# Output projection and first FFN slice in one program, and a new order of the w1 sums

**Profile.** One profiled execution on the slowest core, in us unless ns is written; L12 is line 12 of the kernel. 1 busy time (PEld: TensorE's weight loads), 2 busy tenths in 40 slices (PEclk: granted clock), 3 DMA queues, 4 the chain that ended last, 5 costly groups with the idle time before them and its releaser, 6 DMA issues.

```text
span 1062.0 us, 20834 instructions; the slowest of 8 cores (1044.8 to 1062.0 us)
## 1 busy us (share of the span) xinstructions
PE 918.6 (86%) x6324; PEld 551.0 (52%) x6324; DVE 773.1 (73%) x1347; ACT 554.6 (52%) x1127; POOL 129.7 (12%) x154
## 2 busy tenths in 40 slices
PE   2899569999997867663597999999999999999986
PEld 1444235555554323231475757768485775848532
DVE  4774247888874477776487869879797987979763
ACT  1234367878877456555474615629083562908300
POOL 3320000000000266555000000000000000000000
PEclk9999879999998888877698999999999999999988
DMA  9962777889893436445552620202021020102021
GB/s 201 255 168 85 184 252 234 256 241 264 267 234 91 162 106 209 149 142 175 218 189 80 219 60 36 66 20 81 1 81 21 25 77 20 61 1 81 2 79 40
DMA packets 61358, 136.33 MB, mean 128 GB/s; under 512 B 21954, under 2 KB 28354, under 8 KB 61252
## 3 DMA queue, kind: packets, MB, share of 16 engines
q1 hardware_dynamic: 55668, 126.52, 37.5%
q0 software_dynamic: 5584, 8.49, 5.3%
HBM read 118.31 MB, written 25.17 MB: 135 GB/s over the span
## 4 chain that ended last, share of the span: by engine, by line
PE 48%; DVE 1%; issue 1%; ACT 0%; DVEq 0%; POOLq 0%; POOL 0%; ACTq 0%
PE pA L1080 22%; PE pM L1117 20%; PE pC L1095 6%; PE pC L1106 0%; DVE apar L1295 0%; DVE Hi L1270 0%; ACT Hs L1171 0%; DVE x2re L1240 0%; DVE x4b L1246 0%; DVE H2q L1264 0%; DVE st L1227 0%; PE pC L1101 0%; PE pC L1102 0%; DVE sxB L1345 0%; DVEq L1025 0%
## 5 line engine op out<-in xcount | busy, mean ns | idle before, releaser
L1080 PE MATMUL pA<-x3w,w1r 128*128 128x258 bf16 x2048 | 259.9, 276 | 4.2 <-POOL x3w L1194 4.2
L1117 PE MATMUL pM<-B2all,H2q 128*128 128x512 fp8e4 x1024 | 227.5, 382 | 5.2 <-DVE x4b L1246 5.1
L1080 PEld LDWEIGHTS pA<-x3w,w1r 128*128 128x128 fp8e4 x2048 | 200.2, 98 | 37.6 <-issue 4.4
L1117 PEld LDWEIGHTS pM<-B2all,H2q 128*128 128x128 bf16 x1024 | 100.8, 99 | 124.7 <-issue 9.4
L465 ACT ACTIVATE Ex<-pS,negC 128x384 bf16<-128x384 f32 (+1 forms) x256 | 129.8, 568 | 38.7 <-PE pS L359 38.7
L1158 ACT CAST Ab<-pA 128x258 bf16<-128x258 f32 x256 | 94.9, 374 | 92.9 <-PE pA L1080 81.9
L1295 DVE TENSOR_REDUCE apar<-Hs 128x256 f32<-128x2048 f32 x32 | 117.4, 3670 | 7.9 <-ACT Hs L1171 6.7
L1161 ACT ACTIVATE Hs<-pA,cws 128x256 f32<-128x256 f32 x96 | 46.1, 480 | 109.6 <-DVE Hi L1270 109.6
L1171 ACT ACTIVATE Hs<-pC,cbs,mwc 128x256 f32<-128x256 f32 x160 | 91.6, 573 | 15.7 <-DVE Hi L1270 9.2
L819 PE MATMUL po<-wvs,aT 128*128 128x512 bf16 x256 | 73.9, 441 | 11.7 <-ACT aT L836 11.5
L1095 PE MATMUL pC<-Ab,diag 128*128 128x256 bf16 x480 | 79.0, 273 | 1.1 <-DVE sxB L1345 0.7
(11 more groups left out here) (137 smaller groups left out, 1254.2 us busy)
## 6 DMA issues: line engine op xcount, KB each, us to landing
wst<-w1t SPq DMA_DIRECT2D x64, 512.0 KB, 6.2
wst<-w2t SPq DMA_DIRECT2D x32, 512.0 KB, 6.3
xin<-x SPq DMA_DIRECT2D x16, 512.0 KB, 7.9
xre<-x SPq DMA_DIRECT2D x16, 512.0 KB, 4.8
x2sp<-x2f SPq DMA_DIRECT2D x16, 512.0 KB, 5.6
x2re<-w2t SPq DMA_DIRECT2D x16, 512.0 KB, 5.4
x4b<-w2t SPq DMA_DIRECT2D x16, 512.0 KB, 5.5
x2re<-x2sp SPq DMA_DIRECT2D x16, 512.0 KB, 5.1
```

Source lines behind the costliest of these rows:

```text
L1080: ins = e.matmul(pA[n % 3][:, 0:258], w1r[:, d * DH + h * 128:d * DH + (h + 1) * 128], x3w[s % 2][:, d * 260 + 1:d * 260 + 259], start=(d ...
L1117: ins = e.matmul(pM[i * 2 + ofs][:, :], H2q[sm % 2][:, h * TS + i * 128:h * TS + (i + 1) * 128], w2r[:, h * D + ofs * 512:h * D + (ofs + 1 ...
```

**Old kernel.**

| what | value |
|---|---|
| median of 3 runs | 1068.91 us (1066.28 to 1126.29) |
| profiled execution, its own time | 1063.73 us |
| its span on the slowest core | 1062.0 us |
| TensorE, VectorE, ScalarE busy | 86%, 73%, 52% |
| mean granted clock, core 6 | 0.939 |
| projection: granted clock, 400 to 420 us | 0.84 |
| first and last start of the projection's statistics (line 884) | 360.4 and 490.6 us |
| matmuls with w2 (line 1117), eight slices | 227.5 us |
| matmuls with w1 (line 1080), 256 chunks | 259.9 us |
| one maximum of 8 chunks on VectorE (line 1295) | 3.67 us |

**Computes.**

```python
x = x + _layernorm(attn(_layernorm(x)))   # 16 heads, window of 128 keys either side, ends in "@ wo + bo"
x = x + _layernorm(ffn(_layernorm(x)))
# attn: q, k, v = x @ w + b; softmax over 3 blocks of 128 keys, band |col - row| <= 128; out @ wo + bo
# ffn:
h = bit_linear(x, w1)          # act_quant per token (127 / max|x|), weights to -1, 0, 1 by mean|w|
h = depthwise_conv1d(h)        # 3 taps along the tokens, per hidden channel (4096)
h = silu(h)
return bit_linear(h, w2)       # again a scale per token: the maximum over all 4096 channels
```

**Modification.** The second program and the third become one. Buffers that were allocated twice are now views of one tile `tm`, so that loads of w2 start only when the projection is through with it; `q16`, `x3q`, `dqs` and the PSUM tile of the transposes have one buffer instead of two. The chunks of slice 0 are dealt out over the projection's turns from turn `FT` on, three per turn; three of its four maxima stand in turns 10, 13 and 16. The signs of w2 all stand in slice 1. The first four tiles go straight to `x3w` without a store and a load. In the first program the sums of w1 come five per turn from turn 16, and stand ahead of the Q, K evictions.

```diff
-        return list(range(7 + 3 * (t - 16), min(10 + 3 * (t - 16), 24)))
+        return list(range(7 + 5 * (t - 16), min(12 + 5 * (t - 16), 24)))
...
-                for G in qk_turn(t):
-                    qk_evac(G)
                 for k in sum_turn(t):
                     if act_sums(k):
                         sum_piece(k)
+                for G in qk_turn(t):
+                    qk_evac(G)
...
+    FT = 6
...
         @blk.sync
+            for i in range(3):
+                e.wait_ge(s_x2st[i], 16 * ((NT - i + 2) // 3))
+            e.wait_ge(s_xc, NT)
+            e.wait_ge(s_q16, NT)
             for k in range(HCH):
...
         @blk.tensor
+            def first_slice():
+                a_chunk(0)
+                a_chunk(1)
+                for h in range(HCH):
+                    if h + 2 < HCH:
+                        a_chunk(h + 2)
+                    conv_chunk(h)
+                    yield
+
+            first = first_slice()
+            o_transpose(0)
+            for t in range(NT + 3):
+                if t < NT:
+                    project(t)
+                if t + 1 < NT:
+                    o_transpose(t + 1)
+                if t >= FT:
+                    next(first, None)
+                if t >= 3:
+                    x3_transpose(t - 3)
+                if t >= FT:
+                    next(first, None)
+                    next(first, None)
+            for _ in first:
+                pass
+            e.wait_ge(s_y, NT)
+            a_chunk(HCH)
+            a_chunk(HCH + 1)
+            for s in range(1, NS):
...
         @blk.scalar
+            def project_norm(t):
+                e.wait_ge(s_onb, t + 1)
...
+                    ins = e.activation(out=x2f[t % 3][:, ofs * 512:(ofs + 1) * 512],
+                                       in_=pM[2 * (t % 2) + ofs][:, :], func=AF.Identity,
+                                       bias=nbA[t % 2][:, :], scale=rsA[t % 2][:, :])
...
+            o_evac(0)
+            for t in range(NT + 3):
+                if t + 1 < NT:
+                    o_evac(t + 1)
+                if t >= FT:
+                    chunks(1)
+                if t >= 3:
+                    x3_evac(t - 3)
+                if t >= FT:
+                    chunks(1)
+                if 1 <= t <= NT:
+                    centre(t - 1)
+                if t < NT:
+                    project_norm(t)
+                if t >= FT:
+                    chunks(1)
+                if 2 <= t < NT + 2:
+                    x3_scale(t - 2)
...
         @blk.vector
+            for t in range(NT + 2):
+                if t < NT:
+                    o_stats(t)
+                if 1 <= t <= NT:
+                    x2_stats(t - 1)
+                if t < NT:
+                    o_bias(t)
+                if t >= 2:
+                    x3_quant(t - 2)
+                if t == FT + 4:
+                    absmax(0, 0)
+                if t == FT + 7:
+                    absmax(0, 1)
+                if t == FT + 10:
+                    absmax(0, 2)
+            absmax_first3()
+            absmax(0, 3)
+            token_max(0)
+            token_scale(0)
+            quantise(0)
+            signs = w2_signs()
+            for s in range(1, NS):
...
                     for g in range(3):
-                        for _ in range(11):
+                        for _ in range((28, 20, 16)[g]):
                             next(signs, None)
                         absmax(s, g)
```

More of the change, by code:

```diff
@@ L678, in build_nc @@
     xhr = xh.ap().rearrange("p (t k c) -> p t k c", t=NT, k=2)
+    RA = 12
+    Ab = [sb(ffnw, f"Ab_{i}", [128, 258], BF16) for i in range(RA)]
+    Hs = sb(ffnw, "Hs", [128, HCH * TS], F32)
+    apar = sb(ffnw, "apar", [128, 4 * TS], F32)
+    amx = sb(ffnw, "amx", [128, TS], F32)
+    borow = sb(ffnw, "borow", [2, D], BF16)
+    bo2, bolo = Hs[0:2, 0:D], Hs[0:2, D:2 * D]
+    bohi = Hs[0:2, 2 * D:2 * D + D // 2].bitcast(BF16)
+    tm = sb(ffnw, "tm", [128, 11264], F32)
+    xre = [tm[:, i * D:(i + 1) * D] for i in range(3)]
@@ new lines, in build_nc @@
+    x2f = [tm[:, 3072 + i * D:3072 + (i + 1) * D] for i in range(3)]
+    xcn = [tm[:, 6144 + i * D:6144 + (i + 1) * D] for i in range(2)]
+    aT = [tm[:, 8192 + i * 512:8704 + i * 512].bitcast(BF16) for i in range(2)]
+    q16 = tm[:, 9216:9728].bitcast(I16)
+    x3q = tm[:, 9728:10240].bitcast(BF16)
+    x3st = [tm[:, 10240 + i * 512:10752 + i * 512].bitcast(BF16) for i in range(2)]
+    Hi = [tm[:, i * 512:(i + 1) * 512].bitcast(I16) for i in range(3)]
+    dgr = tm[:, 1536:1792]
+    sxB = tm[:, 1792:2048]
@@ new lines, in build_nc @@
+    t16f = [tm[:, 2048 + i * 512:2560 + i * 512].bitcast(I16) for i in range(2)]
+    x2re = [tm[:, 3072 + i * D:3072 + (i + 1) * D] for i in range(2)]
+    x4b = [tm[:, 5120 + i * D:5120 + (i + 1) * D] for i in range(2)]
+    H2q = [wvs.ap(), tm[:, 7168:11264].bitcast(BF16)]
+    wst4 = [x2re[0], x2re[1], x4b[0], x4b[1]]
+    st12 = sb(ffnw, "st12", [128, 12], F32)
+    agA = [sb(ffnw, f"agA_{i}", [128, 2], F32) for i in range(2)]
+    veA = [sb(ffnw, f"veA_{i}", [128, 1], F32) for i in range(2)]
@@ new lines, in build_nc @@
+    rsA = [sb(ffnw, f"rsA_{i}", [128, 1], F32) for i in range(2)]
+    nbA = [sb(ffnw, f"nbA_{i}", [128, 1], F32) for i in range(2)]
+    agB = [sb(ffnw, f"agB_{i}", [128, 2], F32) for i in range(3)]
+    veB = [sb(ffnw, f"veB_{i}", [128, 1], F32) for i in range(3)]
+    rsB = [sb(ffnw, f"rsB_{i}", [128, 1], F32) for i in range(3)]
+    amx1 = sb(ffnw, "amx1", [128, 1], F32)
+    qsc = sb(ffnw, "qsc", [128, 1], F32)
+    dqs = sb(ffnw, "dqs", [128, 1], F32)
+    mh4 = sb(ffnw, "mh4", [128, 1], F32)
@@ new lines, in build_nc @@
+    ones1 = sb(ffnw, "ones1", [2, 128], BF16)
+    vmx = sb(ffnw, "vmx", [128, 2], F32)
+    vrc = sb(ffnw, "vrc", [128, 2], F32)
+    sg = [sb(ffnw, f"sg_{i}", [128, 2], F32) for i in range(3)]
+    sg2 = [sb(ffnw, f"sg2_{i}", [128, 2], F32) for i in range(3)]
+    st24 = sb(ffnw, "st24", [128, 24], F32)
+    ag4 = sb(ffnw, "ag4", [128, 4], F32)
+    vae = sb(ffnw, "vae", [128, 2], F32)
+    mhalf = sb(ffnw, "mhalf", [128, 2], F32)
+    rsq = sb(ffnw, "rsq", [128, 2], F32)
+    rrn = sb(ffnw, "rrn", [128, 2], F32)
@@ L679, in build_nc @@
+    nbn = sb(ffnw, "nbn", [128, 2], F32)
+    pA = [ps(ffnw, f"pA_{i}", [128, 512], F32) for i in range(3)]
+    pC = ps(ffnw, "pC", [128, 512], F32)
+    pM = [ps(ffnw, f"pM_{i}", [128, 512], F32) for i in range(4)]
+    ptr = pA[2].ap().bitcast(BF16)
     s_x3l = sems("s_x3l", 2)
     s_w1, s_dg, s_bo = sem("s_w1"), sem("s_dg"), sem("s_bo")
[L682 to L710, removed]
@@ L939, in build_nc @@
-    st4.close()
-    bwo.close()
-    st5 = contextlib.ExitStack()
-    RA = 12
-    Ab = [sb(st5, f"Ab_{i}", [128, 258], BF16) for i in range(RA)]
-    Hs = sb(st5, "Hs", [128, HCH * TS], F32)
-    Hi = [sb(st5, f"Hi_{i}", [128, 4 * TS], I16) for i in range(3)]
-    H2q = [sb(st5, f"H2q_{i}", [128, HCH * TS], BF16) for i in range(2)]
-    apar = sb(st5, "apar", [128, 4 * TS], F32)
-    amx = sb(st5, "amx", [128, TS], F32)
-    vmx = sb(st5, "vmx", [128, 2], F32)
-    vrc = sb(st5, "vrc", [128, 2], F32)
@@ L953, in build_nc @@
-    dgr = sb(st5, "dgr", [128, TS], F32)
-    sxB = sb(st5, "sxB", [128, TS], F32)
-    sg = [sb(st5, f"sg_{i}", [128, 2], F32) for i in range(3)]
-    sg2 = [sb(st5, f"sg2_{i}", [128, 2], F32) for i in range(3)]
-    st24 = sb(st5, "st24", [128, 24], F32)
-    ag4 = sb(st5, "ag4", [128, 4], F32)
-    vae = sb(st5, "vae", [128, 2], F32)
-    mhalf = sb(st5, "mhalf", [128, 2], F32)
-    rsq = sb(st5, "rsq", [128, 2], F32)
-    rrn = sb(st5, "rrn", [128, 2], F32)
-    nbn = sb(st5, "nbn", [128, 2], F32)
@@ L964, in build_nc @@
-    x4b = [sb(st5, f"x4b_{i}", [128, D], F32) for i in range(2)]
-    x2re = [sb(st5, f"x2re_{i}", [128, D], F32) for i in range(2)]
-    pA = [ps(st5, f"pA_{i}", [128, 512], F32) for i in range(3)]
-    pC = ps(st5, "pC", [128, 512], F32)
-    pM = [ps(st5, f"pM_{i}", [128, 512], F32) for i in range(4)]
     s_x2l = sems("s_x2l", 2)
     s_out = sems("s_out", 2)
-    wst4 = [x2re[0], x2re[1], x4b[0], x4b[1]]
-    t16f = [sb(st5, f"t16f_{i}", [128, 1024], I16) for i in range(2)]
     s_w2ld = sems("s_w2ld", 4)
@@ L1027, in _, with xre_load, w1_load, x2_store @@
         def _(e):
+            def xre_load(t):
+                e.dma_start(out=xre[t % 3], in_=dx[t * 128:(t + 1) * 128, :]).then_inc(s_xre[t % 3], 16)
+            def w1_load(d):
+                e.dma_start(out=w1r[:, d * DH:(d + 1) * DH], in_=dw1f[:, d * DH:(d + 1) * DH]
+                            ).then_inc(s_w1, 16)
+            def x2_store(t):
+                e.wait_ge(s_x2, t + 1)
+                e.dma_start(out=dx2[t * 128:(t + 1) * 128, :], in_=x2f[t % 3]).then_inc(s_x2st[t % 3], 16)
+            def x3_store(t):
+                e.wait_ge(s_x3ev, t + 1)
+                e.dma_start(out=dx3t[t, :, :], in_=x3st[t % 2]).then_inc(s_x3st[t % 2], 16)
             def x3_load(s):
```

(278 more changed lines are left out.)

268 lines of the change are left out of this document (40 added, 228 removed).

**After the run.** New time over old: 1.0278, so slower.

| | before | after |
|---|---|---|
| median of the runs | 1069.39 us | 1096.16 us |
| ratio of the times, 95% interval | | 1.0278 (1.0249 to 1.0307) |
| span of the profiled execution, slowest core | 1062.0 us | 1094.0 us |
| attention starts, median of 8 cores | 139.6 us | 138.0 us |
| first projection statistics to first token scale, median | 211.8 us | 220.0 us |

What follows compares the result with a forecast made beforehand. Three places were to decide: attention's start, the projection and the signs of w2. The terms -3, -16 and +15 sum to about -4, with perhaps 2 us from a fuller TensorE clock: 1063 us, range 1036 to 1083.

Steps and rivals of the forecast that it cites:

- the order of the sums: Ahead of attention: five w1 sums per turn keep loads going, though Q, K evictions stand behind sums; 3 us won.
- The step on the signs: Slice 1: all 64 sign operations of w2 follow quantisation, fourth maximum 70 us after the scale instead of 51; 15 us lost.
- The step on the projection: Merged projection with three chunks per turn from turn 6: quantisation starts at 556 instead of 572.3 us; 16 us won.
- the ring: Merged projection turn: a loop through both statistics, centring, normalising, third chunk on ScalarE, convolution and next projection, 12.4 us a turn.
- tail: After the last projection: statistics, two quantisations, two maxima and token scale, 32 us more.
- My strongest way to the slower side: Third-chunk loop stretches to 14.5 us under low clock and half-speed product, giving 1085 us; slower had chance 0.12.

**Why the prediction was wrong.**

**The cause of the measured time.** I forecast 1063 us. The kernel took 27 us more (1096.16 against 1069.39, ratio 1.0278), and the main cause is that all 64 sign operations of w2 now stand in slice 1. Because the loads' buffers are taken over from the projection, none can run in slice 0, where before half of them ran beside TensorE's chunks. With the signs placed so in the old kernel, and nothing else changed, it took 1090.52 us beside 1065.30, ratio 1.0221 (1.0163 to 1.0279). The time from the first token scale to the second went from 63.7 us to 88.0 us in the changed kernel and to 86.1 us in that run. The rest is the merged projection, which lost 8 us instead of winning 16, less what the new order of the sums gave.

**The step that failed most is another.** My terms were 16 us won by the merged projection, 15 lost by the signs and 3 won by the order of the sums. By the medians of the cores it was 8 lost, 24 lost and 2 won. The term of the projection was off by 24 us and had the wrong sign; that of the signs was off by 9.

**The step on the signs: right in mechanism, too small.** I had VectorE's list in slice 1 set the time and put its cost at 15 us; it was 24.4 (first to last token scale 459.3 us instead of 434.9). I summed 12 us of quantisation, 42 us of signs and four maxima to 70 us, and put the waits for the pieces of w2 at nothing. They were 9.8 us, and slice 1's token maximum came 80.1 us after slice 0's scale. With 28 of the 32 loads left out (so that most of w2 had the signs of other pieces) it came after 69.2 us, which is the sum without waits; the cost was then 13.7 us, near my 15, and the kernel took 1082.45 us. From 600 to 620 us, in the midst of the signs, the DMA engines were 92% busy at 291 GB/s. The Trainium skill ("HBM Reference", Specifications (TRN2)) gives about 358 GB/s as a core's share with both cores of a pair streaming; this trace stays below that. In the old kernel the same pieces were spread over slices 0 and 1, from 521 to 614 us, and VectorE waited 2.3 us for them in slice 1.

**The step on the projection: the ring was there, but not closed where I said, and the clock was left at its best.** I forecast turns of 12.4 us, a first scale 196 us after the first statistics, and so 16 us won. It came after 219.1 us on the slowest core. The ring, a chain of waits that closes once a turn, is ScalarE's in-order list, of 7.9 us with one wait of 1.2 us in it, and TensorE's third convolution, projection and transposes, of 5.5 us, each waiting for the other: 13.4 us. I had led it through the two statistics instead, but those were ready 1.5 us before ScalarE came to centring. With the third chunk ahead of centring and normalising, the turn is 11.6 us, the scale comes after 196.3 us, and the whole kernel took 1067.09 us, 1.0015 (0.9996 to 1.0034) of the old kernel's time, with the signs of w2 still all in slice 1. The difference of 23 us on the slowest core is: 9 us for turns of 13.4 instead of 12.4; 4.4 us for the first turn with chunks, 17.8 instead of 13.4 (16.0 on cores that kept the clock); 7.2 us for turns in which the clock fell; 3.5 us for a tail of 35.5 instead of 32; and 1.0 us less in the first six turns, where luck helped: I took the old kernel's average of 8.7 us for them, but there the first six took only 45.9 us (median of the cores), and in the merged program 51.6. So merging costs 5.7 us before any chunk is dealt out. Several tiles have one buffer there instead of two; no run gives them back alone, so the cause of the 5.7 us is not shown.

**Dealing the chunks out in this order gained next to nothing.** Three chunks in a row take 3 x 1.3 = 3.9 us. The same turns without chunks took 9.2 us in the run that put the chunks behind the projection (1082.55 us in all); with three chunks they took 13.4, so the chunks cost 4.2 us there. To the first scale it was 210.3 and 210.4 us on the two cores that kept full clock, 211.3 us with the chunks behind and 211.8 us in the old kernel. The last two had a granted clock of 0.80 to 0.88 from 400 to 490 us on the cores read, so the dealt-out order was ahead by 1 us only, and that with the fuller clock. With the third chunk moved the turn was 11.6 us, so three chunks cost 2.4 us, and then dealing them out does win. Work of one engine that is laid into another's idle time gains only if the loop of waits does not grow by as much.

**The clock.** Two of the eight cores took 13.4 us in every turn behind the first with chunks; on the six others three or four of eight took 15.0 to 16.3 us, and the first scale came 9 to 12 us later. A turn of 16.2 us on one of the six (457.5 to 473.7 us) had a granted clock of 0.79, and the turn before it, of 13.4 us, 1.00. Until the clock fell, that core and one of the two had the same gaps of 1.2 to 1.7 us inside the turn, and TensorE was 69% busy on both (9.35 us of 13.50, and 27.77 of 40). The Trainium skill ("TensorE: Matmul & The Clock Gate", What's actually happening) says that the gate goes by how busy TensorE has recently been. The trace does not show how that would part these cores. In the turns of 11.6 us TensorE was 80% busy (79.69 us of 420 to 520 us on the slowest core), and the granted clock was 1.00 on all eight cores from 420 to 500 us. My strongest way to the slower side named this low clock and a loop of 14.5 us, at 1085 us. The nine turns with chunks took 132.4 us on the slowest core, 14.7 each, so I had the way, but gave being slower by over 2% only 0.12 and priced the signs beside it too low.

**The order of the sums: right, but small.** I gave 3 us. Alone in the old kernel it gave 1058.61 us beside 1063.65, ratio 0.9939 (0.9915 to 0.9963), and attention started 4.5 us sooner. The Q, K evictions behind the sums do hold TensorE up (4.83 us ahead of the last Q, K group in that run), but its wait ahead of attention fell from 18.95 to 1.04 us, and the loads ran at 199 instead of 180 GB/s from 98 to 118.5 us. That the faster loads are the cause is argued, not shown: no run has the one half of this edit without the other.

**The sum.** By the medians of the cores: 24.4 for the signs, 8.1 for the projection, less 1.6 for the start of attention, is 31, where the ratio gives 29.6 of 1065. By the runs apart: 2.21% for the signs, 0.8% for the projection (8.1 us, from the trace), less 0.61% for the sums, is 2.4%, inside the sum of their intervals and near the measured 2.78%. The gain of the sums is 6.5 us by time and 4.5 us by the start of attention, and the second lies inside the interval of the first. What stays open: what decides on which cores the clock falls, and why the merged program's first six turns are longer.

**What to carry to other kernels.**

When two programs are merged by letting one take over the other's tiles, list what each tile's first use may no longer run beside. Here a pass over 32 pieces lost its free place, and its 24.4 us are more than the 15.5 us that the merged projection won even with its ring opened (196.3 instead of 211.8 us). When work is dealt out into a software-pipelined loop, follow each engine's list around the whole turn, and keep anything that the next turn's first step waits for ahead of work that only the following stage needs. A sum for a list of instructions that consumes transfers needs a second sum, for the transfers at the rate the trace shows under load.

**What was unexpected of the hardware.**

The same program on eight cores fell into two patterns within one execution: two cores kept turns of 13.4 us to the end, with 210.3 and 210.4 us to the first scale, and six came to 219 to 222 us. The same pattern of gaps cost 9 to 12 us on six cores and nothing on two. The shorter turn (11.6 us instead of 13.4) kept the clock at 1.00 on all eight cores from 420 to 500 us and brought the scale forward by 24 us, 8 more than nine turns of it make.
